# Graph layers and expert feed-forward: weight maxima on VectorE, second bias on TensorE, normalised rows on ScalarE

**Trace summary.** One profiled execution on the slowest core, in us unless ns is written; L12 is line 12 of the kernel. 1 busy time (PEld: TensorE's weight loads), 2 busy tenths in 40 slices (PEclk: granted clock), 3 DMA queues, 4 the chain that ended last, 5 costly groups with the idle time before them and its releaser, 6 DMA issues. The chain is left out here.

```text
span 3181.9 us, 55441 instructions
## 1 busy us (share of the span) xinstructions
PE 2998.3 (94%) x17989; PEld 1694.3 (53%) x17989; DVE 1990.0 (63%) x5193; ACT 927.7 (29%) x2064; POOL 268.5 (8%) x380
## 2 busy tenths in 40 slices
PE   6999996789999999999999999999999999988998
PEld 4777774344444444444444444444444444446776
DVE  8999997655555555555554555555466666667776
ACT  4898887011111111111111111111111111116554
POOL 0000000840000000000000000000000000004342
PEclk9999987899999999999999999999999999998999
DMA  4333324322222212222222222222222222211000
GB/s 129 92 92 92 92 82 125 112 85 71 71 71 71 71 61 70 71 71 71 71 71 71 71 71 71 69 68 67 69 82 82 82 82 82 82 37 44 21 24 26
DMA packets 136730, 233.87 MB, mean 74 GB/s; under 512 B 12805, under 2 KB 107140, under 8 KB 136610
## 3 DMA queue, kind: packets, MB, share of 16 engines
q1 hardware_dynamic: 131666, 217.53, 21.1%
q0 software_dynamic: 4944, 14.81, 1.7%
HBM read 186.58 MB, written 45.74 MB: 73 GB/s over the span
## 5 line engine op out<-in xcount | busy, mean ns | idle before, releaser
L1637 PE MATMUL bank<-tab,region 128*128 128x512 f16 x9604 | 2151.5, 381 | 13.9 <-DVE tab L949 13.6
L1637 PEld LDWEIGHTS bank<-tab,region 128*128 128x128 fp8e4 x9604 | 941.8, 98 | 1071.8 <-DVE tab L949 17.8
L1288 ACT ACTIVATE tab<-later 128x539 fp8e4<-128x539 uint8 x588 | 336.1, 675 | 1.9 <-DVE later L866 1.9
L1050 DVE SCALAR_TENSOR_TENSOR region<-bank,c_back,later 128x256 f32<-128x256 f32 x196 | 94.8, 484 | 360.5 <-PE bank L1595 360.5
L833 DVE TENSOR_SCALAR region<-iota_w,src_col,src_w 128x540 bf16<-128x540 int16 x858 | 310.8, 415 | 0.4 <-issue 0.3
L1391 ACT ACTIVATE sd<-mv,eps_c 128x1 f32<-128x1 f32 x196 | 57.8, 295 | 833.0 <-DVE mv L1057 833.0
L1045 DVE TENSOR_TENSOR region<-bank,region 128x256 f16<-128x256 f32 x196 | 83.3, 425 | 283.0 <-ACT region L1387 283.0
L1387 ACT ACTIVATE region<-bank 128x256 f16<-128x256 f32 x196 | 75.1, 383 | 584.8 <-PE bank L1585 584.8
L695 POOL DMA_DIRECT2D region<-in_x x49 | 26.4, 540 | 2116.5 <-DVE tab L1075 2115.1
L1720 PE MATMUL bank<-tab 128*128 128x384 f16 (+1 forms) x816 | 139.5, 326 | 30.4 <-DVE tab L1147 26.8
L1595 PE MATMUL bank<-later,region 128*128 128x256 f16 x1176 | 161.7, 274 | 0.9 <-DVE region L1045 0.9
(11 more groups left out here) (237 smaller groups left out, 2709.0 us busy)
## 6 DMA issues: line engine op xcount, KB each, us to landing
region<-adjacency SPq DMA_DIRECT2D x196, 784.0 KB, 4.3
adjacency<-tab SPq DMA_DIRECT2D x12, 3136.0 KB, 13.6
region<-in_x POOLq DMA_DIRECT2D x48, 128.0 KB, 2.3
out<-region SPq DMA_DIRECT2D x48, 128.0 KB, 1.7
tab<-in_x SPq DMA_DIRECT2D x1, 6016.0 KB
dstf<-in_L_ffn_W POOLq DMA_DIRECT2D x16, 256.0 KB, 3.7
srcf<-in_L_ffn_W POOLq DMA_DIRECT2D x16, 256.0 KB, 3.9
tab<-in_L_ffn_W SPq DMA_DIRECT2D x4, 512.0 KB, 5.2
```

Source lines behind the costliest of these rows:

```text
L1050: tile_own.done(v.scalar_tensor_tensor(out=Z, in0=bank[4][:, 0:D], scalar=c_back[:, ds(n, 1)], in1=bias[:], op0=ALU.mult, op1=ALU.add))
L1288: ins = a.activation(stage[h][:, :, slot, f * LANES:f * LANES + n], counts[:, :, 0:n], ACT.Copy, saturate=False)
L1637: ins = mm(acc[a][:, :], A_s[:, a, m, :], tab[:, here + m, :], start=m == 0, stop=m == T - 1)
```

**Timings so far.**

- median of three runs: 3183.35 us (3171.54 to 3184.22)
- profiled execution: 3183.52 us, span 3181.9 us, mean granted clock 0.972
- busy share: TensorE, VectorE, ScalarE, GpSimd: 94%, 63%, 29%, 8%
- first stage (edges, adjacency, W_in): 0 to about 520 us; VectorE busy 328.15 of 340 us from 60 to 400 us
- four layers: about 533 to 2851 us
- choice of the experts, their weights: 2851 to 2872 us
- expert stage: 2872 us to the end; TensorE busy 236.10 of 259 us from 2890 to 3149 us
- one load of 256 KB of expert weights by GpSimd: 3.7 us from issue to landing
- addition of the two biases ahead of the first hot rows (L794): 1.23 us

**Reference program.**

```python
# graph part
h = x @ W_in + b_in                       # x normalised over its last axis first
for l in range(4):
    msg = jax.ops.segment_sum((h * dinv)[cols], rows, num_segments=n) * dinv
    global_ctx = jnp.mean(h, axis=0) @ Wg[l] + bg[l]
    z = jax.nn.relu((h + msg) @ Wl[l] + bl[l] + global_ctx)
    h = (z - mu) * jax.lax.rsqrt(var + EPS) * gamma[l] + beta[l]
...
# expert part, on xf = layernorm(x + graph result)
logits = jnp.mean(x, axis=1) @ Wr + br    # softmax, capacity scale, softmax, top 2, softmax
h = jax.nn.gelu(jnp.einsum('nd,edf->enf', xf, W1) + b1[:, None, :], approximate=False)
y = jnp.einsum('enf,efd->end', h, W2) + b2[:, None, :]
out = jnp.einsum('ne,end->nd', w_dense, y).reshape(B, S, D)
out = _layer_norm(out + x, gamma, beta)   # then added to the input of the expert part
```

**Modification.** GpSimd no longer touches the experts' weights. The first layer is taken out of the loop over layers; in it ScalarE issues two loads of 256 KB in every round of three tiles, and VectorE reduces each to a largest magnitude with one 128x512 instruction (32 in all). The bound is now made of that maximum, without the square root. At the start the rows of x are loaded in six pieces, the constants of the layers in one load each and behind x, and the addition of the two layer biases moves behind the scaling of the layer weights. In the expert stage ScalarE makes the normalised rows (Identity with scale and bias), TensorE adds the second bias by one product with three bfloat16 rows for each tile (VectorE prepares the rows at the end of the first group), VectorE adds beta, and the turns of a group's tiles, with their splits, come earlier in the group. In the choice stage rows are turned before the last softmax, each expert's load is issued once its own index is read, and the first W1 half is split before the scales are worked out.

```diff
-        xf_s = scratch(2 * SUP * D, first).rearrange("p (u f) -> p u f", f=D)
         b2_s = scratch(TOP * D, first).rearrange("p (a f) -> p a f", a=TOP)
         b2c = scratch(D, first)
+        b2_part = scratch(3 * D // 2, first).bitcast(BF16).rearrange("p (k f) -> p k f", k=3)
+        b2_rest = scratch(2 * D, first).rearrange("p (k f) -> p k f", k=2)
...
+        xf_s = layer_rows[:, 0:4 * SUP, :]
+        b1_all = sb("b1_all", [P, EX, FC])
+        ones_b = sb("ones_b", [P, P], BF16)
+        off_all = sb("off_all", [P, T])
...
+            one(0, 0, False)
+            with eng.Fori(1, LAYERS - 1) as l:
...
+            sp.wait_ge(raw_set, 2)
+            sp.dma_start(X[:, 0, :], x[0:P, :]).then_inc(x0_in, 16)
...
+            for c in range(MLOOP):
+                t, n = 1 + c * XT, XT if c < MLOOP - 1 else XT - 1
+                sp.dma_start(X[:, t:t + n, :], x[t * P:(t + n) * P, :].rearrange("(t p) f -> p t f", p=P)).then_inc(x_in[c], 16)
+            sp.dma_start(X[0:LAST, T - 1, :], x[(T - 1) * P:N, :]).then_inc(x_in[MLOOP - 1], 16)
+            for s, v in ((gam, gamma), (bet, beta), (blg, bl)):
+                sp.dma_start(s[:], v.rearrange("(o l) f -> o l f", o=1).to_broadcast([P, LAYERS, D])).then_inc(wts_in, 16)
...
+                sp.dma_start(bg_s, bg.rearrange("(o l) f -> o l f", o=1).to_broadcast([P, LAYERS, D])).then_inc(wl_in, 16)
                 sp.dma_start(Wl_s, Wl.rearrange("l (k p) f -> p l k f", p=P)).then_inc(wl_in, 16)
+                sp.dma_start(b1_all[:], b1.rearrange("e (p c) -> p e c", c=FC)).then_inc(b1_in, 16)
...
-            def fetch(c):
-                if c > 1:
-                    pool.wait_ge(scan_done, c - 1)
-                if c < len(pieces):
-                    nc.gpsimd.dma_start(scan_s[c % 2].rearrange("p (e c) -> p e c", e=EX),
-                                        pieces[c]).then_inc(scan_in[c % 2], 16)
-                else:
-                    nc.gpsimd.dma_start(scan_s[c % 2][:, 0:EX * FC].rearrange("p (e c) -> p e c", c=FC),
-                                        b1.rearrange("e (p c) -> p e c", c=FC)).then_inc(scan_in[c % 2], 16)
-
-            def square(x):
-                own.done(nc.gpsimd.tensor_tensor(x, x, x, ALU.mult))
-                own.hold()
-
-            def total(sums, width, to):
-                while width > 1:
-                    width //= 2
-                    own.hold()
-                    own.done(nc.gpsimd.tensor_tensor(to if width == 1 else sums[:, :, 0:width], sums[:, :, 0:width],
-                                                     sums[:, :, width:2 * width], ALU.add))
-            sums = [w[:, 0:SCAN].rearrange("p (e c) -> p e c", e=EX) for w in (src_col, src_w)]
-            for m in sums:
-                own.done(nc.gpsimd.memset(m, 0.0))
-            own.wait()
-            fetch(0)
-            for c in range(len(pieces)):
-                fetch(c + 1)
-                m = sums[c // each]
-                hold(pool, scan_in[c % 2], (c // 2 + 1) * 16)
-                square(scan_s[c % 2])
-                if c:
-                    pool.wait_ge(scan_done, c)
-                nc.gpsimd.tensor_tensor(m, m, scan_s[c % 2].rearrange("p (e c) -> p e c", e=EX),
...
-            def residuals(t):
-                r = rows(t)
-                if t >= 3 * SUP:
-                    pool.wait_ge(y_taken, t - 3 * SUP + 1)
-                hold(pool, xf_ready, t + 1)
-                nc.gpsimd.tensor_tensor(xfb[0:r, t % (3 * SUP), :], xf_s[0:r, t % (2 * SUP), :], b2c[0:r, :],
-                                        ALU.add).then_inc(pre_done, 1)
-                nc.gpsimd.tensor_tensor(H[0:r, t, :], H[0:r, t, :], fbet[0:r, :], ALU.add).then_inc(pre_done, 1)
-            hold(pool, ew_ready, 1)
-            for t in range(2 * SUP):
-                residuals(t)
-            for i in range(GR + 1):
-                for u in range(SUP):
-                    if 0 <= (i - 1) * SUP + u < T:
-                        rsqrt((i - 1) * SUP + u)
-                    if (i + 2) * SUP + u < T:
-                        residuals((i + 2) * SUP + u)
+            for t in range(T):
+                rsqrt(t)
...
-            dve.wait_ge(wts_in, WTS)
-            own.done(v.tensor_tensor(blg[:], blg[:], bg_s[:], ALU.add))
...
-                        dve.wait_ge(x_in if k else x0_in, 32 if k else 16)
+                        dve.wait_ge(x_in[i] if k else x0_in, 32 if k and i == MLOOP - 1 else 16)
...
+            dve.wait_ge(wts_in, WTS)
...
+            own.done(v.tensor_tensor(blg[:], blg[:], bg_s, ALU.add))
+            own.wait()
...
+                    if first and a in (1, 2):
+                        dve.wait_ge(scan_in[a - 1], i * 16 + 16)
+                        v.tensor_reduce(w_lim[:, ds(i + (a - 1) * 2 * EX, 1)], scan_s[a - 1], AX, ALU.max,
+                                        apply_absolute_value=True).then_inc(scan_done, 1)
...
+                if first:
+                    dve.wait_ge(scan_done, 2 * LOOP + 2)
+                    v.tensor_tensor(e_lim[:, 0:2 * EX], w_lim[:, 0:4 * EX:2], w_lim[:, 1:4 * EX:2],
+                                    ALU.max).then_inc(lim_set, 1)
+                    dve.wait_ge(b1_in, 16)
+                    v.tensor_reduce(e_lim[:, 2 * EX:], b1_all[:], AX, ALU.max, apply_absolute_value=True).then_inc(lim_set, 1)
             layers(dve, one)
             dve.wait_ge(xsum, T)
             dve.sem_inc(hsum_ready, 1)
+            v.scalar_tensor_tensor(out=off_all[:], in0=mv_all[:, :, 0], scalar=-1.0, in1=rstd_all[:], op0=ALU.mult,
+                                   op1=ALU.mult).then_inc(off_set, 1)
...
-            def xf(t):
-                r = rows(t)
-                if t >= 2 * SUP:
-                    dve.wait_ge(xfT_done, t - 2 * SUP + 1)
-                    dve.wait_ge(pre_done, 2 * (t - 2 * SUP) + 1)
-                v.tensor_scalar(xf_s[0:r, t % (2 * SUP), :], H[0:r, t, :], mv_all[0:r, t, 0:1], rstd_all[0:r, t:t + 1],
-                                ALU.subtract, ALU.mult).then_inc(xf_ready, 1)
...
             w1_low(0)
-            for u in range(SUP):
-                xf(SUP + u)
+            dve.wait_ge(w_spread, 1)
...
+            def b2_rows():
+                few = slice(0, 3)
+                dve.wait_ge(b2_in, 16 * TOP)
+                own.done(v.tensor_scalar(b2c[few], b2_s[few, 0, :], b2_scale[few, 0:1], None, ALU.mult))
+                own.wait()
+                own.done(v.scalar_tensor_tensor(out=b2c[few], in0=b2_s[few, 1, :], scalar=b2_scale[few, 1:2], in1=b2c[few],
+                                                op0=ALU.mult, op1=ALU.add))
+                own.wait()
+                rest = b2c[few]
+                for k in range(3):
+                    own.done(v.tensor_copy(b2_part[few, k, :], rest))
+                    own.wait()
+                    if k < 2:
+                        own.done(v.tensor_tensor(b2_rest[few, k, :], rest, b2_part[few, k, :], ALU.subtract))
+                        own.wait()
+                        rest = b2_rest[few, k, :]
+                own.done(v.tensor_scalar(b2_part[few, 0, :], b2_part[few, 0, :], ident[few, 0:1], None, ALU.mult))
+                own.wait()
+                for k in range(1, 3):
+                    own.done(v.scalar_tensor_tensor(out=b2_part[few, 0, :], in0=b2_part[few, k, :],
+                                                    scalar=ident[few, k:k + 1], in1=b2_part[few, 0, :], op0=ALU.mult,
+                                                    op1=ALU.add))
+                    own.wait()
+                dve.sem_inc(ew_ready, 1)
 
             def ffn(i):
                 def mine(f):
@@ -1233,31 +1214,31 @@
                     if u < in_group(i - 1):
                         step((i - 1) * SUP + u)
 
-                def after(u):
+                def turned(u):
                     if u < in_group(i + 1):
                         xf_low((i + 1) * SUP + u)
-                    if u < in_group(i + 2):
-                        xf((i + 2) * SUP + u)
+                late = in_group(i - 2) == SUP
                 mine(0)
                 mine(1)
-                if in_group(i - 2) == SUP:
+                if late:
                     gathered((i - 1) * SUP - 1)
+                turned(0)
                 mine(2)
-                if in_group(i - 2) == SUP:
+                if late:
                     result((i - 1) * SUP - 1)
                 before(0, gathered)
-                after(0)
                 mine(3)
                 before(0, result)
                 mine(4)
+                turned(1)
                 mine(5)
+                turned(2)
                 before(1, gathered)
-                after(1)
                 mine(6)
                 before(1, result)
                 mine(7)
...
+                    b2_rows()
                     for a in range(TOP):
                         w2_low(a)
...
+                    if isinstance(l, int) and l == 0 and s == 0:
```

(185 more changed lines are left out.)

30 lines of the change are left out of this document (8 added, 22 removed).

**Estimate beforehand.** TensorE, gapless through most of four layers, was taken as the bound, with gains only where it waits: 40.7 + 3 + 4 + 2 + 16.5 = 66 us, so 3117 us, between 3096 and 3142 us with 8 chances in 10.

**After the run.** Change in run time: -1.7%.

The kernel after takes 3126.14 us (median of four runs, 3123.83 to 3128.96) against 3180.54 us before (3171.54 to 3184.22). The ratio is 0.9833, 95% interval 0.981 to 0.9857: faster by 1.7%, some 54 us. The profiled execution took 3126.55 us, with a span of 3124.9 us against 3181.9.

The account below looks back on a forecast made before the run.

Parts of the forecast that it names:

- the expert stage: Expert stage: earlier turns remove nearly all of TensorE's 26.8 us wait, less bias products and row preparation; net about 16.5 us.
- layer 0: Layer 0: without GpSimd's work stretching VectorE's operations, TensorE regains 40.7 us, plus some 3 us ahead of that window.
- The new work on VectorE is free in layer 0: Layer 0: 32 new reductions, about 0.7 us each, fit into VectorE's slack of several us per tile.
- The strongest rival: Layer 0: late weight loads and reductions (82 us) delay tiles, about 3199 us; no own chance, slower overall 0.02.
- The start: Start: the wait for x (2.8 us) and the bias addition (1.2 us) leave VectorE's path, gaining 4 us.
- The choice of the experts: Choice stage: the first W1 split no longer stands behind the scales, gaining about 2 us.
- the bias product: Expert stage, on TensorE: 49 bias products at 0.116 us each cost 5.7 us.
- The ten operations that prepare the rows: Expert stage: ten dependent small VectorE operations before the first down product cost some 4.6 us.
- the removed wait: Expert stage: TensorE waits 26.8 us for split turned tiles; the earlier turns should remove nearly all.
- rest of the layers: Four layers, where most time lies: TensorE has no gap there, so the change does nothing.

**Why the prediction was right in its sum and wrong in one stage.**

The forecast was 3117 us in a range of 3096 to 3142, faster with a chance of 0.95; the kernel takes 3126.14 us. Direction and range hold. The forecast gain was 66 us, counted from 3183.35 us, and the measured one 54 from 3180.54 (57.0 between the profiled spans). Of the 9 us between 66 and 57.0, the expert stage alone missed by 10.

**Main cause: GpSimd's squares and additions over the experts' weights no longer run beside VectorE in layer 0.** This was forecast with 43.7 us (40.7 from the count of TensorE's products in two stretches of 114 us, 366 beside GpSimd and 569 without it, and some 3 us ahead of them). Between the end of the first stage and the eighth turn the trace gives 44.5 us (48.18 less 3.65). With the operations left out and every load of GpSimd kept, the kernel of before fell from 3182.43 to 3138.27 us, 44.2 us. With the loads left out and the operations kept, its one run took 3168.94 us beside 3178.67 of before, and its turns came 31.0 us later than with the loads alone. So the operations cost 31 us by themselves; the loads cost nothing alone, and some 14 us more where GpSimd issues them between the operations, which then last for seven tiles instead of four. The forecast named only the operations, and its size held because it was counted with both at work.

The way from GpSimd to TensorE is seen in the kernel before. Its operations stretch VectorE's own (1.80 and 1.49 us instead of 0.35 and 0.48), the turn that stands next in TensorE's fixed order comes late, and the granted clock falls (0.89 on average in that stretch, 1.00 in the next). TensorE's waits for the turned tile from 546 to 2860 us (us in total, times, longest; seven of the eight, and all but 2 us, lie in the first tiles of layer 0), and four rows of its timeline:

```profile
PE bank L1585 <- DVE region L1038: 30.5, 8, 5.4
...
567.19 1.80 DVE L1036 TENSOR_SCALAR region<-region,c_read 128x256 f32<-128x256 f32 x1
...
583.78 1.27 POOL L681 TENSOR_TENSOR src_col<-src_col,dstf 128x512 f32<-128x512 f32 x1
583.85 0.41 DVE L1034 TENSOR_TENSOR region<-bank,region 128x256 f32<-128x256 f32 x1
584.41 0.79 DVE L1036 TENSOR_SCALAR region<-region,c_read 128x256 f32<-128x256 f32 x1 [0.15 <-DVE region L1034]
```

The section "Who interferes with whom" of the Trainium skill's page "SBUF — State Buffer" bears on it: VectorE and GpSimd share one pair of SBUF ports, on which an instruction has an exclusive lock; a VectorE instruction with two SBUF inputs contends with a GpSimd instruction that reads SBUF, one in a two-port mode contends with GpSimd too, and one with at most one SBUF input outside these modes does not. This case agrees where it can be seen: beside GpSimd's addition of 583.78 us the operation whose first operand lies in a PSUM bank (L1034) kept 0.41 us, the batch statistics kept 0.43 beside a square, and the tensor-scalar operation at 584.41 us took 0.79 us instead of 0.35 and ended some 0.15 us after the addition did.

**The new work on VectorE is free in layer 0: right.** The 32 reductions take 0.68 us each, none waited for its load, and TensorE was busy all of 564 to 678 us. The strongest rival, late loads that hold the tiles up (3199 us), did not happen: ScalarE issues the first two at 578.75 and 579.23 us, they take 2.6 and 2.9 us to landing (medians), and the reductions that read them start at 584.05 and 595.50 us.

**The start: 4 us forecast, 3.65 measured.** The wait of 2.8 us for the bulk of x and the bias addition of 1.2 us are gone from there; the addition now stands ahead of the first turn, where it takes 1.23 us.

**The choice of the experts: 2 us forecast, 1.8 measured.** In the kernel before, seven small operations that work out the scales stand ahead of the first W1 split on VectorE, from 2869.56 to 2870.80 us; in the kernel after they run behind it. No run takes this step alone.

**The expert stage: 16.5 us forecast, 6.3 measured. This step failed, in the size of one term and in the reason given for another.** The term is the bias product, put at 0.116 us as one 128x256 product among 24, 5.7 us in all. In the stream it costs 0.31 us, some 15 us in 49 tiles: with the products alone taken out the kernel took 3113.01 us, 13.1 us less, and a group of three tiles 16.32 us instead of 17.27. The shape makes it dear: over 128 rows, 125 of them zero, the same product cost 0.107 us (0.32 us a group) and the kernel took 3118.37 us, 7.8 us less than with three rows. So the forecast price is that of a full-height product, and using only three rows costs 0.2 us more each.

The section "Key Properties" of the Trainium skill's page "TensorEngine Tiling (Array Packing)" says that changing the tiling mode, not just the tile, drains TensorE. An extra 0.11 us ahead of the three-row product and 0.10 us behind it would fit such a change there and back. That this is what the 0.2 us are, no run here shows; the runs show only that they go with the row count.

The ten operations that prepare the rows were forecast at 4.6 us. They take 4.0 us on VectorE, ahead of the W2 halves, and the kernel without them (and without the products) took 3108.98 us, 4.0 us less than the one without the products; in the traces the group concerned is 4.8 us shorter. The forecast did not name the clock: after the pause of 4.22 us the first down products took 4.88 us instead of 2.79. Without the preparation the pause was 1.1 us and they took 2.78.

The reason that fell is that of the removed wait. TensorE's 26.8 us of waiting for split turned tiles did go down to 2.4 us, as forecast, but not mainly for the earlier turns, so that this number held by luck. With the turns back at their old places the kernel took 3129.44 us, 3.3 us more, and a group 17.57 us. Without the 0.94 us of its three bias products that group would take 16.63 us (an estimate, from the price just measured), against 18.20 before, so 1.6 us a group were gained without moving a turn, and the move added 0.3 us. In the kernel before, GpSimd added bias and beta in this stage, two of VectorE's last operations of a tile took 0.95 and 0.83 us beside it instead of 0.48, and VectorE also made the rows; the last split of a group began 2.1 us after ScalarE's half was ready, and 0.32 us after it in the new kernel with the old turns. So most of this gain too looks like time that VectorE got back; this is inferred from what was left, as no run put GpSimd's additions or VectorE's rows back. How it divides between the two stays open.

| part | forecast gain, us | measured, us |
|---|---|---|
| layer 0 | 43.7 | 44.5 |
| start | 4 | 3.65 |
| choice of the experts | 2 | 1.8 |
| expert stage | 16.5 | 6.3 |
| rest of the layers | 0 | 0.7 |
| sum | 66 | 57.0 between the spans |

**What to carry to other kernels.**

Work on an engine that is idle is not free if it slows the engine on the path: where GpSimd's operations run beside VectorE's, compare the time of the same VectorE instruction in both stretches, and count TensorE's products in equal windows, which gives the loss at once. Put the short reduction on VectorE itself and the loads on another queue, if VectorE has slack. And price an inserted product by its shape in the stream: a product over a few rows between full ones cost three times a full-height one here, so that padding it with zero rows was faster.

**What the runs showed of the hardware.**

- Operations of GpSimd and loads issued by it differ: 32 squares and 32 additions of 128x512 elements, run between its loads, made six of TensorE's steps of 11.45 us into 15 to 20 us and a seventh into 13.1; the same operations without the loads made four steps into 15 to 19 us. The 32 loads of 256 KB issued by GpSimd alone (132 GB/s in all) left the step at 11.45 us.
- Beside an addition of GpSimd on SBUF data, VectorE's addition with its first operand in PSUM kept 0.41 us, while its tensor-scalar operation on SBUF data took 0.79 us instead of 0.35.
- A 3-row bfloat16 product of 256 columns between 128-row float16 products takes 0.31 us of TensorE's stream, the same with 128 rows 0.107 us.
- After a pause of 4.22 us TensorE ran 24 products in 4.88 us at a granted clock of 0.54; after a pause of 1.1 us in the kernel without the bias rows it ran them in 2.78 us at 1.00.
